# Writing out the batch loop of a gated cross-attention and ternary feed-forward kernel

## The diff under test

The loop on the engines is gone. All 36 rounds are written out by Python, each with the batch number as a constant, and with the test that leaves out steps of batches below 0 or above 31.

```diff
-            for t in range(-2, 4):
-                iteration(t, t % 2, True)
-            with eng.Fori(4, B - 3, 2) as t:
-                iteration(t, 0, False)
-                iteration(t + 1, 1, False)
-            for t in range(B - 2, B + 2):
+            for t in range(-2, B + 2):
                 iteration(t, t % 2, True)
```

## What the kernel has to compute

```python
# x, ctx: (32, 128, 512) f32; Wq (512, 128), Wkv (1024, 128), Wout (128, 512); w_gate, w_up (2048, 512), w_down (512, 2048)
def xattn(x, ctx):                                # per batch, channels x positions
    q = einsum('oc,bcn->bon', Wq, x);  k, v = split(einsum('oc,bcm->bom', Wkv, ctx), 2, axis=1)
    sim = einsum('bhdi,bhdj->bhij', heads(q), heads(k))          # 8 heads of 64
    out = einsum('bhij,bhdj->bhid', softmax(sim), heads(v))
    return einsum('oc,bcn->bon', Wout, merge(out)) + bout[None, :, None]

def h_bitlinear(x, w):
    return einsum('bsh,oh->bso', act_quant(fwht(x)), weight_quant(w))   # 8-bit rows, ternary weights

x = x + tanh(g_xattn) * xattn(layernorm(x), ctx)
h = layernorm(x)
x = x + tanh(g_ffn) * h_bitlinear(silu(h_bitlinear(h, w_gate)) * h_bitlinear(h, w_up), w_down)
```

## Where the time went without the edit

| | before |
|---|---|
| time, median of 3 (range) | 2587.28 us (2583.74 to 2588.03) |
| the profiled execution, its span | 2588.75 us, 2586.9 us |
| TensorE matmul (PE) busy | 2262.3 us, 87% |
| VectorE (DVE) busy | 2015.1 us, 78% |
| ScalarE (ACT) busy | 1696.5 us, 66% |
| GpSimd (POOL) busy | 1476.2 us, 57% |
| chain that ended last | PE 64%, DVE 21%, issue 12% |
| instructions, and the queues that bring them | 65614; 3.28 MB and 1.32 MB |

### Its profile

The page is one execution under the profiler, slowest core; times in us unless marked ns, Lnnn a source line. Parts: engine busy times, 40 slices in busy tenths (PEclk is TensorE's granted clock), DMA queues, the critical chain, the costliest instruction groups (busy, mean ns, idle before and its releaser), DMA issues.

```text
span 2586.9 us, 65614 instructions
## 1 busy us (share of the span) xinstructions
PE 2262.3 (87%) x21510; PEld 1352.9 (52%) x21510; DVE 2015.1 (78%) x3822; ACT 1696.5 (66%) x2589; POOL 1476.2 (57%) x1382
## 2 busy tenths in 40 slices
PE   3669999989899998989989898998989999898986
PEld 0335555655555555555555554555555555555553
DVE  6778888778788787878878788787878878788865
ACT  2657766766666676766766676676666667677661
POOL 0566666566565565556656566566656556556560
PEclk6779999999999999999999999999999999999998
DMA  6422222211121221221211222221112122122100
GB/s 201 143 54 53 56 55 58 57 45 50 51 63 50 57 57 39 59 54 50 63 51 47 52 52 57 57 55 46 50 51 62 51 56 58 39 59 54 49 11 9
DMA packets 144729, 147.71 MB, mean 57 GB/s; under 512 B 28912, under 2 KB 127984, under 8 KB 143088
## 3 DMA queue, kind: packets, MB, share of 16 engines
q1 hardware_dynamic: 144368, 143.11, 20.7%
HBM read 33.69 MB, written 8.39 MB: 16 GB/s over the span
## 4 chain that ended last, share of the span: by engine, by line
PE 64%; DVE 21%; issue 12%; POOL 1%; DVEq 1%; ACT 1%; DMA 0%; SPq 0%; POOLq 0%; ACTq 0%
PE psA L851 7%; PE psS L871 6%; PE psS L872 6%; DVE hb L652 6%; PE psC L946 5%; PE psC L974 5%; DVE neg_max L557 5%; PE psC L997 4%; PE psX L908 4%; PE psO L887 4%; PE psO L889 4%; PE psO L888 3%; PE psA L796 3%; PE psC L965 2%; PE psA L797 2%
## 5 line engine op out<-in xcount | busy, mean ns | idle before, releaser
L471 POOL TENSOR_TENSOR P_hl<-P,P_hl 128x512 f16<-128x512 f32 x1024 | 1218.5, 1213 | 687.1 <-ACT P_hl L751 686.9
L557 DVE TENSOR_REDUCE neg_max<-psA 128x1 f16<-128x512 f32 x1024 | 697.4, 687 | 325.2 <-PE psA L851 320.4
L744 ACT ACTIVATE P<-psS 128x512 f32<-128x512 f32 x1024 | 612.0, 598 | 401.0 <-PE psS L872 373.7
L751 ACT CAST P_hl<-P 128x1024 f16<-128x1024 f32 x512 | 536.2, 1047 | 31.1
L851 PE MATMUL psA<-k,q 128*128 128x512 f16 x1024 | 410.9, 401 | 131.9 <-DVE neg_max L557 79.5
L887 PE MATMUL psO<-v_hi,P_hl 128*128 128x65 f16 x4096 | 451.3, 199 | 38.3 <-DVE O L579 35.8
L887 PEld LDWEIGHTS psO<-v_hi,P_hl 128*128 128x128 f16 x4096 | 392.5, 101 | 120.8 <-DVE O L579 77.0
L888 PE MATMUL psO<-v_lo,P_hl 128*128 128x64 f16 x4096 | 449.4, 197 | 0.0
L889 PE MATMUL psO<-v_hi,P_hl 128*128 128x65 f16 x4096 | 449.3, 198 | 0.0
L871 PE MATMUL psS<-q,k 128*128 128x512 f16 x1024 | 406.2, 397 | 43.5 <-issue 41.9
L888 PEld LDWEIGHTS psO<-v_lo,P_hl 128*128 128x128 f16 x4096 | 391.0, 102 | 44.2 <-issue 6.1
(11 more groups left out here) (126 smaller groups left out, 3475.4 us busy)
## 6 DMA issues: line engine op xcount, KB each, us to landing
q<-qk SPq DMA_DIRECT2D x768, 64.0 KB, 2.0
k<-qk SPq DMA_DIRECT2D x768, 64.0 KB, 2.0
xt<-in_x SPq DMA_DIRECT2D x32, 256.0 KB, 2.7
ct<-in_ctx SPq DMA_DIRECT2D x32, 256.0 KB, 2.9
out_y<-yo SPq DMA_DIRECT2D x32, 256.0 KB, 2.0
hb<-in_w_gateT SPq DMA_DIRECT2D x4, 1024.0 KB, 6.9
hb<-in_w_upT SPq DMA_DIRECT2D x3, 1024.0 KB, 4.9
hb<-in_w_downT SPq DMA_DIRECT2D x3, 1024.0 KB, 5.5
```

The source lines that it names most:

```text
L471: G.tensor_tensor(P_hl[:, h % 2, 1, 2 * pr + k, :], P[:, c % 2, k * N:k * N + N], P_hl[:, h % 2, 0, 2 * pr + k, :], ALU.subtract).then_inc ...
L557: V.tensor_reduce(neg_max[:, i // NT, i % NT:i % NT + 1], a_bank("a_max", i), AX.X, ALU.max, negate=True).then_inc(max_taken, 1)
L744: S.activation(P[:, c % 2, (jt % 2) * N:(jt % 2 + 1) * N], psS[:, u % 2, :], ACT.Exp).then_inc(p_done, 1)
L751: S.copy(P_hl[:, h % 2, 0, 2 * pr:2 * pr + 2, :], P[:, c % 2, :].rearrange("p (t i) -> p t i", t=2)).then_inc(p_hi, 1)
```

## Forecast, written ahead of the run

The prediction took TensorE's queue to bound the steady state and the jump back the end of each turn. Keeping the first 268.2 and last 246.6 us, with 27 x 73.6 = 1987 us between, gave 2502 us; forecast 2503 us, 2488 to 2524 us.

## On the chip

Change in run time: -1.7%.

The written-out kernel takes 2542.4 us (median of 4 runs, 2539.55 to 2544.98) against 2587.49 us before: a ratio of 0.983, 95% interval 0.982 to 0.984, or 45 us less. The forecast was 2503 us, 2488 to 2524 us: a gain of 84 us, of which 45 us came.

A forecast was written before the change was run, and what follows sets the result against it.

The forecast's parts named there:

- the jump back: End of each loop turn: TensorE waits 3.70 us, on the path that sets the end; removing it is the gain.
- the 73.6 us batch: Loop's shorter batch, between two stores of y, taken as the jump-free price for all 27 intervals, 1987 us.
- The sum, 2502 us: First 268.2 us and last 246.6 us stay; the 27 intervals between become 27 x 73.6 = 1987 us.
- the pair that the prediction read as proof that straight code keeps up: Two batches already written out ahead of the loop, 148.5 us with the loop's entry; at that pace 2520 us in all.
- TensorE's queue sets the length of a batch: Steady state between two stores of y: TensorE busy for 68.44 of 73.6 us, the other engines for less.
- The 13 turns: Loop's turns of two batches each, counted from the 26 stores with a register move ahead of them.
- The other 3.0 us of the 6.7 us: Batch with the jump, beyond TensorE's 3.70 us stop: refilling the pipeline between engines, clock at 0.94 instead of 0.98.
- Cheaper waits may take some tenths off each batch: Waits in every batch: without register arithmetic they may save some tenths of a us per batch.
- The other side, straight code waiting for its own instructions, 2683 us: Straight code waits as long as the jump once per batch: all 27 intervals 80.3 us; slower by over 0.2%: 0.03.

## Review

### Why the prediction was half right

**The main cause of the outcome: the loop's far jumps, 12 of them at some 3.5 us.** The prediction said that the jump back stands on the path that sets the end, and that removing it is what the change is worth. This held. The same 24 batches took 1845.0 us with 12 jumps, 1823.9 us with 6 of them (24 of the rounds in six loops of two turns, the rest written out) and 1802.1 us with none: 3.5 to 3.6 us for each, in one execution of each kernel. The 12 stops of TensorE in the kernel before add up to 41.9 us, 3.5 us each. TensorE's own branch lasts 3.4 to 4.1 us when it jumps and 0.08 us when it falls through, and an empty loop that jumps back over a few instructions, 13 times on every engine, left the time at 2545.64 us, its longest branch at 0.244 us. So it isn't the branch but its distance in instructions. The kernel before agrees: GpSimd and SyncE jump back over the same two rounds, 141 and 154 instructions for them, and go on after 0.3 us; ScalarE and VectorE, with 446 and 499, go on after 2.5 to 3.1 us. In the 5 us from TensorE's branch the trace shows six instruction packets of 8 and 16 KB, and 0.6 in 5 us elsewhere. The Trainium skill, "Runtime: NRT & Kernel Launch", section "Instruction fetch mechanics", says that a jump to a target outside the few pages an engine holds has to wait for that page to be fetched. The trace agrees, with 3.4 to 4.1 us for TensorE's branch over two rounds and 0.244 us at most for the one over a few instructions.

**The step that failed: the 73.6 us batch taken as the batch without a jump.** In the kernel before, the two batches of a turn take 73.6 and 80.3 us, and the prediction took the shorter one as the price of a batch without a jump, 27 times. Written out, a batch takes 75.03 us on average (from the store at 266.1 to that at 2292.1, 27 intervals), and 27 x 1.43 us is 39 us. The sum, 2502 us, fell 43 us short of the profiled execution, 2544.98 us; for the rest, it ended with the start of the last store and left out the 5.1 us behind it, and the stretches before and after the 27 batches came out 0.8 us shorter together. The batch of 80.3 us had not only lost to the jump: the batch after it was also shorter than one with no jump near. A pair with a jump is 153.9 us, a pair without is 150.3 us (2 x 75.17), so the jump is worth 3.6 us, and not the 6.7 us between the two halves. The trace of before held the right number, in a batch between the start and the first jump (at 533.9 us):

```profile
415.80:491.20 75.40, 69.32 (x674) 42.01 (x672) 60.37 (x120) 51.85 (x80) 46.20 (x44) 0.95 0.21 54
```

The two batches ahead of it took 73.3 and 74.3 us, so the pair that the prediction read as proof that straight code keeps up was still on its way up. Its 148.5 us were also not the pair: that stretch ran from the instruction that writes y to the register move ahead of a later transfer, and from one writing of y to the next but one it is 147.6 us.

The prediction also held that TensorE's queue sets the length of a batch, as TensorE is the busiest. In the written-out kernel the chain of work that ended last is TensorE for 59%, VectorE for 17% and GpSimd for 10%, and one step of GpSimd moved, with TensorE's work as it was, took 18 us off the kernel.

**What makes the difference of 1.5 us.** Up to 30 us after the store of y, the short batch of before, which follows a jump, and the written-out one run alike: on VectorE each step starts within some 0.3 us of the same time. Then they part. In the short batch TensorE falls to 1.2 GHz at 30.1 us, for 3.4 us. In most written-out ones it falls at 34.2 to 34.7 us, for 6.8 us, and GpSimd stands 4.49 us instead of 1.70 us before the remainder of x (what x loses when it is rounded to f16). Two edits to the written-out kernel, each aimed at one of the two, made the batch shorter. With 17 useless products per batch where TensorE would stand idle for 1.71 and 2.54 us, the clock stayed at 2.4 GHz, GpSimd's stop fell to 2.82 us, the batch took 74.1 us, and the kernel 2519.15 us. With GpSimd's order changed, so that its wait for x no longer holds the exponentials behind it, the stop was 0.5 us at most, the clock stood at half about as long as before, the batch took 74.3 us on average, and the kernel 2524.54 us. So GpSimd's order costs by itself. The clock's share by itself is not shown, as GpSimd's stop follows the clock: in the written-out kernel, 19 batches with 6.8 us at half clock take 75.2 us and have a stop of 4.49 us, and five with 3.4 us take 74.6 to 75.0 us and have some 4.0 us. Both edits together were not tried. A third idea, that one step of VectorE's Hadamard transform ahead of a projection's remainder sets the batch, fell: with the order of the two reversed the kernel took 2546.58 us, and TensorE waited for VectorE's next step instead. Why the stretch at 1.2 GHz comes earlier in the batch after a far jump is open. A jump is not needed for it: the first batch of the written-out kernel, which has no jump, falls to 1.2 GHz at 29.5 us for 3.4 us and takes 73.8 us.

**The 13 turns.** The loop has 13 turns, as the prediction counted, but 12 jumps: the last turn falls through, and the list of waits had 12 stops. The sum did not use the number.

**The other 3.0 us of the 6.7 us, taken as the refilling of the pipeline with a lower clock.** This went wrong with the main step. The batch with the jump is 5.1 us longer than one of 75.2 us, and the batch behind it 1.6 us shorter, which leaves 3.5 us for the pair. In the batch with the jump the clock falls to 1.2 GHz a second time, 45 to 49 us behind the store, in TensorE's stop or right behind it, for 3.4 or 6.8 us. How much of the 5.1 us is due to this was not separated from the stop.

**"Cheaper waits may take some tenths off each batch".** Nearly: with the batch number in registers and no jump near, a batch took 75.30 us, on constants 75.17 us. The 7,666 instructions fewer of the written-out kernel are worth 1 to 3 us, an estimate from these two batches (24 x 0.13 us) and from the three times of 24 batches above (21.8 us for the last six jumps with the registers, 21.1 us for the first six).

**The other side, straight code waiting for its own instructions, 2683 us.** The argument was that written-out code might stop once in every batch, as long as the jump does. It does not happen: the written-out kernel has no stop of TensorE between rounds, and no batch of its middle is longer than 75.2 us.

### What to carry to other kernels

A loop on the engines whose turn is long, as here, costs one far jump a turn, some 3.5 us here, and little for its registers; more work in a turn, or none of the loop, buys that back. To price a stop that comes in every second batch, set a whole period against batches that have had no stop for a while: the batch right after a stop is not a normal one. And when waits stand one behind the other in-order queues, look for the one instruction whose wait holds others that are ready: moving GpSimd's one step was worth 18 us.

### What the hardware showed that was not expected

Useless work made the kernel faster. In the written-out batches of the middle TensorE idled for 1.71 and 2.54 us within 9 us, and in or shortly behind the second gap its clock fell to 1.2 GHz for 6.8 us, in five of 24 for 3.4 us; 3.99 us of products in these gaps kept it at 2.4 GHz and took 23 us off the kernel (2542.4 to 2519.15 us). The Trainium skill, "TensorE: Matmul & The Clock Gate", section "Part 1: The HAM clock gate", puts it so: "the default state is throttled, and activity releases the throttle". The runs agree: the granted clock of a batch rose from 0.95 to 1.00.

The same branch instruction takes TensorE 0.08 us when it falls through, about 0.2 us when it jumps a few instructions back, and 3.4 to 4.2 us when it jumps two rounds back. GpSimd, whose two rounds are 141 instructions, goes on 0.3 us after the same jump.
